# GRU cells with features on partitions, in 64x64 quarters of the TensorE array, and their results turned back to rows before the state enters

## The chip, the cores and the metric

The kernel runs on one core of a Trainium2 chip. The metric is the device time of one execution in microseconds (us), the median over several executions. The inputs lie in HBM when it starts, and the output has to be there when it ends. TensorE is called PE here, VectorE DVE, ScalarE ACT, GpSimd POOL, and SyncE SP.

## What is computed

Two graph layers over N = 4096 nodes with 64 features, sharing one sparse 4096 x 4096 matrix `adj`. Layer 0 has an "edge" and a "node" GRU cell on the normed features `h`, and adds both, scaled by the diagonal of `adj`. Layer 1 is a product with a matrix of weights that decay with the rank of an entry in its row.

```python
def gru_cell(x, h, w_ih, w_hh, b_ih, b_hh):
    gi = x @ w_ih.T + b_ih
    gh = h @ w_hh.T + b_hh
    ir, iz, inn = jnp.split(gi, 3, axis=1)
    hr, hz, hn = jnp.split(gh, 3, axis=1)
    r = jax.nn.sigmoid(ir + hr)
    z = jax.nn.sigmoid(iz + hz)
    n = jnp.tanh(inn + r * hn)
    return (1.0 - z) * n + z * h
# layer 0, with h = relu(layernorm(x)) and A = adj without its diagonal
node_support = concatenate([(A > 0) @ h, (A < 0) @ h], axis=1)
edge_output = gru_cell(node_support, h, w_ih_e, w_hh_e, b_ih_e, b_hh_e)
edge_support = gat(h, A, A, W_gat, a_gat)
node_output = gru_cell(edge_support, h, w_ih_n, w_hh_n, b_ih_n, b_hh_n)
x = x + d[:, None] * edge_output + d[:, None] * node_output
# layer 1, with h = relu(layernorm(x)); w = mask * 0.5 ** (how many of the row's entries follow)
x = x + w @ (h @ weight) + bias
```

## The kernel before

P = 128 partitions; the nodes are 32 "slots" of 128. `xs` and `h` hold rows: node on the partition, slot and feature beside it. The kernel has four stages.

**Streaming (0 to about 204 us).** SP loads `adj` in 64 tiles of 1 MB (128 x 2048). ACT writes their signs as one byte an entry, PE makes two products of every tile, `tile_products` and `mask_products`, into eight banks of PSUM `ps`, DVE counts entries, and POOL splits `h` into three bf16 parts.

**Change of phase (204 to 234 us).** ACT and DVE move the sums out of PSUM: into `X1` (support) and `Y` (attention), where a feature lies on a partition and the nodes along a row. PE counts the entries that follow (`count_behind`), from which ACT makes `room` (`make_room`, L388), DVE works out attention weights, PE spreads them over partitions (`spread_weights`), and DVE scales `Y` by them (`mix`, L653). PE turns `h` so that its features lie on partitions (`turn`), and ACT or DVE copy that into the upper half of `X1` (`turn_out`, L408).

**Loop (234 to 369 us).** It runs over 16 groups `g` of two slots. For a group PE makes the two cells (`cells_x`, `cells_y`): per slot a bf16 product with a row of biases (3 x 512), an f32 product with `gru_w` (128 x 448, the nodes as the stationary operand, so that the result has nodes on partitions) and one with `gate_w` (128 x 192). ACT makes both gates (`gates`, L419) and the tanh (L423), DVE what lies between and behind them (`candidates`, L662 and L664; `states`, L670 to L690, the new `xs` and its mean and variance), and POOL the norm of the new rows and its three bf16 parts (`norm`, L298 to L317, ten dependent steps). With these parts as the stationary operand PE makes the decayed products (`decayed`, 48 products of 128x64 by 512 a group; 2 slots). Their moving operand are decayed weights, which DVE codes (`code`, L610) and ACT, for one in four halves DVE, opens out into one of seven places (`weigh`, L400 and L618). A place is used again only once PE has used it (`weights_used`). All products of a pair with 64 columns go to the two halves of PSUM's partitions (c = 0 and 1).

The order on each engine is written out by hand. PE runs the cells three groups ahead:

```python
for g in range(GROUPS):
    pe.wait_ge(gru_p, GP * (g + 1))
    ...
    decayed(g, 0)
    if g + 3 < GROUPS:
        cells(g + 3)
    decayed(g, 1)
```

**End (369 to 382 us).** A product with the weight of layer 1 (`w1_s`), the sum with `xs`, to which POOL has added the bias, and the stores.

PE's helper `mm` (L750) records every product, so all of them have that line. An f32 product is two records in the trace, each with its own load of the stationary operand, a bf16 product is one.

## Time and profile before

| what | value |
|---|---|
| median of three runs | 385.26 us (384.89 to 387.81) |
| the profiled execution, its own time | 383.46 us |
| its span, first to last instruction | 381.6 us |
| PE busy | 356.0 us (93%) |
| DVE, ACT, POOL busy | 282.0, 259.4, 191.5 us |
| mean granted clock of PE | 0.984 |
| chain that ended last | PE 83%, DVE 8%, the rest 9% |

The profiled execution is 1.8 us below the median and takes 1.9 us more than its span. Times in a trace count from the start of the span. A matmul's row has start and duration, merged over neighbours of one kind; since matmuls are pipelined, the distance between starts tells what one costs, and the duration of a single one is longer. Where a row has brackets, they tell how long its engine had been idle and what it waited for.

### The profile page before, as it was taken

The numbers are of one execution on the slowest core, as the hardware profiler recorded it, in microseconds if no ns is written. First come the engines' busy times: TensorE is split into PE (matmuls) and PEld (weight loads), VectorE is DVE, ScalarE is ACT, GpSimd is POOL, SyncE is SP. The second block draws the span as 40 slices with busy tenths as digits, with TensorE's granted clock in tenths as the row PEclk, the third lists the DMA queues.
The fourth block names the chain that finished last, engine by engine and source line by source line (L and its number), as shares of the span: only waits on it lengthen the run. The fifth ranks groups of instructions, "written<-read, shape, count | busy, mean of one in ns | idle before, by whom it ended". The sixth has DMA issues, their size and how long they took to land.

```text
span 381.6 us, 6968 instructions
## 1 busy us (share of the span) xinstructions
PE 356.0 (93%) x2412; PEld 182.1 (48%) x2414; DVE 282.0 (74%) x701; ACT 259.4 (68%) x268; POOL 191.5 (50%) x386
## 2 busy tenths in 40 slices
PE   2899999999999999999999895989999999999891
PEld 0455555555555555555557462444444444444460
DVE  2578777777777777777777577699988878888831
ACT  4658787768766768667668974758776677777600
POOL 6374555443644335443410017497666666566850
PEclk9999999999999999999999997999999999999997
DMA  7999998999999999999932000000000000000003
GB/s 284 363 420 378 346 362 345 363 352 352 343 343 361 349 357 338 343 351 359 343 145 57 0 2 0 2 1 0 3 0 2 2 2 0 2 0 2 0 2 117
DMA packets 11621, 70.52 MB, mean 185 GB/s; under 512 B 2103, under 2 KB 2494, under 8 KB 3390
## 3 DMA queue, kind: packets, MB, share of 16 engines
q1 hardware_dynamic: 11576, 70.03, 49.2%
q8 instruction: 20, 0.33, 0.4%
q14 instruction: 19, 0.16, 0.1%
q10 hardware_dynamic: 6, 0.00, 0.0%
HBM read 68.46 MB, written 1.05 MB: 182 GB/s over the span
## 4 chain that ended last, share of the span: by engine, by line
PE 83%; DVE 8%; issue 2%; ACT 2%; POOL 1%; DMA 1%; SPq 0%; ACTq 0%; DVEq 0%
PE ps L750 83%; DVE signs L610 2%; DMA tiles<-in_adj 1%; ACT counts L400 1%; DVE xs L680 1%; DVE dd_t L674 1%; DVE dd_t L672 1%; DVE signs L618 1%; DVE dd_t L670 1%; DVE rz_t L676 0%; DVE tiles L653 0%; ACT room_t L388 0%; DVE counts L618 0%; DVE moments L684 0%; DVE mean_var L690 0%
## 5 line engine op out<-in xcount | busy, mean ns | idle before, releaser
L348 ACT ACTIVATE signs<-tiles 128x2048 fp8e4<-128x2048 f32 x64 | 121.8, 1904 | 45.0 <-DVE tiles L549 39.5
L750 PE MATMUL ps<-signs,stage_b 128*64 128x512 fp8e4 (+1 forms) x1092 | 132.9, 380 | 2.2 <-DVE signs L618 2.2
L750 PE MATMUL ps<-tiles,h 128*64 128x512 f32 x512 | 124.2, 600 | 8.0 <-DVE tiles L549 6.9
L750 PEld LDWEIGHTS ps<-signs,stage_b 128*64 128x64 bf16 x1092 | 73.7, 110 | 72.1 <-issue 35.4
L750 PEld LDWEIGHTS ps<-tiles,h 128*64 128x64 f32 x512 | 44.3, 138 | 48.9 <-issue 42.0
L498 DVE TENSOR_SCALAR signs<-signs 128x1024 uint16<-128x1024 uint16 x64 | 28.0, 438 | 38.1 <-PE ps L750 37.8
L247 POOL TENSOR_TENSOR stage_b<-h,ones 128x64 bf16<-128x64 f32 x32 | 16.4, 512 | 77.0 <-PE ps L750 73.1
L513 DVE TENSOR_TENSOR signs<-room_t,signs 128x1024 uint16<-128x1024 uint16 x64 | 47.0, 735 | 0.0
L400 ACT ACTIVATE signs<-signs,flag_off 128x2048 int16<-128x2048 uint8 x20 | 39.6, 1993 | 6.6 <-DVE tiles L618 5.0
L610 DVE TENSOR_TENSOR signs<-room_t,signs 128x1024 uint16<-128x1024 uint16 x64 | 42.5, 699 | 1.8 <-ACT room_t L388 1.7
L298 POOL TENSOR_TENSOR rs_nm<-mean_var,consts_t 128x2 f32<-128x2 f32 x16 | 9.4, 589 | 51.9 <-DVE mean_var L690 51.9
L750 PE MATMUL ps<-counts,stage_b 128*64 128x512 bf16 x228 | 29.3, 407 | 5.2 <-POOL stage_b L317 4.2
L750 PE MATMUL ps<-gru_w,tiles 128*128 128x448 f32 x64 | 32.7, 592 | 0.0
L517 DVE TENSOR_SCALAR room_t<-signs 128x1024 uint16<-128x1024 uint16 x64 | 30.4, 474 | 0.1
L502 DVE TENSOR_SCALAR signs<-signs 128x1024 uint16<-128x1024 uint16 x64 | 29.7, 464 | 0.1
L400 ACT ACTIVATE counts<-signs,flag_off 128x2048 int16<-128x2048 uint8 x14 | 27.7, 1993 | 0.0
L419 ACT ACTIVATE rz_t<-ps 128x512 f32<-128x512 f32 x16 | 9.6, 597 | 26.4 <-PE ps L750 24.0
L400 ACT ACTIVATE tiles<-signs,flag_off 128x2048 int16<-128x2048 uint8 x13 | 25.8, 1991 | 0.0
L750 PE MATMUL ps<-tiles,stage_b 128*64 128x512 bf16 x216 | 25.2, 380 | 0.0
L300 POOL TENSOR_TENSOR rs_nm<-rs_nm,consts_t 128x2 f32<-128x2 f32 x16 | 23.8, 1486 | 1.3
L750 PEld LDWEIGHTS ps<-counts,stage_b 128*64 128x64 bf16 x228 | 13.4, 116 | 18.5 <-issue 7.5
L339 ACT ACTIVATE h<-xs,rs_nm 128x64 f32<-128x64 f32 x32 | 12.3, 431 | 13.3 <-POOL rs_nm L235 13.2
(125 smaller groups left out, 418.5 us busy)
## 6 DMA issues: line engine op xcount, KB each, us to landing
tiles<-in_adj SPq DMA_DIRECT2D x64, 1024.0 KB, 5.2
out<-xs SPq DMA_DIRECT2D x4, 256.0 KB, 2.0
xs<-in_x SPq DMA_DIRECT2D x1, 960.0 KB, 7.4
tiles<-tiles SPq DMA_DIRECT2D x4, 128.0 KB, 2.4
xs<-in_x SPq DMA_DIRECT2D x1, 64.0 KB, 2.1
signs<-in_win SPq DMA_DIRECT2D x1, 48.0 KB, 3.9
gru_w<-in_wie SPq DMA_DIRECT2D x1, 32.0 KB, 9.2
gru_w<-in_whe SPq DMA_DIRECT2D x1, 32.0 KB, 8.7
```

Of the source, the lines that this page charges most:

```text
L247: pool.tensor_tensor(hi, hs, ones[:, 0:F], ALU.mult).then_inc(staged, 1)
L300: pool.tensor_tensor(rs, rs, c_half, ALU.pow).then_inc(gru_p, 1)
L339: act.activation(h[:, it * 2 + b, :], xs[:, it * 2 + b, :], ACT.Relu, bias=rs_nm[:, 1, b:b + 1], scale=rs_nm[:, 0, b:b + 1]).then_inc(h_re ...
L348: act.activation(signs[:, it * (2 * N) + u * TW:it * (2 * N) + (u + 1) * TW].bitcast(FP8), tiles[:, u * TW:(u + 1) * TW], ACT.Sign, accum_ ...
L400: act.activation(places[n % DEPTH], codes[:, n * TW:(n + 1) * TW], ACT.Relu, bias=flag_off[:, :], scale=float(UNIT)).then_inc(weighed, 1)
L419: act.activation(rz[:, :, :, :], A, ACT.Sigmoid).then_inc(gru_a, 1)
L498: dve.tensor_scalar(half_of(n), half_of(n), ONE_BITS * 257, None, ALU.bitwise_and).then_inc(stripped, 1)
L502: dve.tensor_scalar(half_of(n), half_of(n), TO_MARK, None, ALU.mult).then_inc(marked, 1)
L513: dve.tensor_tensor(half_of(n), room_of(half), half_of(n), ALU.add).then_inc(lane_coded, 1)
L517: dve.tensor_scalar(room_of(half), half_of(n), (FLAG - 1) * 257, None, ALU.bitwise_and)\
L610: dve.tensor_tensor(half, room_pairs[:, v * (TW // 2):(v + 1) * (TW // 2)], half, ALU.add).then_inc(coded, 1)
L750: return pe.matmul(dst, lhsT, rhs, start=start, stop=stop, skip_group_check=True)
```

## The change

The cells now run over 8 units `u` of four slots, with features on partitions throughout. `unit_slots` picks slots so that a unit is 256 neighbouring columns of `X`, `Y` and the turned state `HT`, in each half of the partitions. `cells_mm` makes four products for every part of a gate: weights 64x64 stationary, 256 nodes moving, one in each quarter of the array (rows: which half of the nodes; columns: edge or node cell), in banks 4 to 7. A unit takes 24 such products (r and z from the state, r and z from the inputs, hidden part, input part). Biases enter ACT's and DVE's instructions per partition (`cell_b`) rather than through a product. The second gate is made as one minus z by a negative scale. DVE multiplies it with the tanh (`states`, one instruction), PE turns this product and the factor back to rows and adds edge and node in the same product, with `both` as moving operand (`to_rows`, 8 products of 128x128 by 64 a unit), and DVE adds the state there: `new_rows`, x + d (A - (B - 2) h).

`turn` makes 64-column halves, DVE copies two of its results and ACT the two others; PE turns all of `h` before the loop; ACT's table for the sigmoid is loaded after all of `room`; the four SBUF-to-SBUF copies of `X1` by SP and the row of biases go. The biases are read from HBM with the feature on the partition. The order of slots in `code`, `weigh`, `norm` and `decayed` follows `unit_slots`; banks 0 to 3 and the count of decayed products stay as they are.

```diff
-GV, GA, GP = 12, 2, 10
+GV, GA, GP = 15, 3, 10
...
-            for n, b in enumerate((bie, bhe, bin_, bhn)):
-                sp.dma_start(bias_in[:, n * G:(n + 1) * G], b.rearrange("(a n) -> a n", a=1)).then_inc(bias_loaded, 16)
+            for rows, at, b in ((slice(0, F), 0, bie), (slice(0, F), 3, bhe), (slice(F, P), 0, bin_), (slice(F, P), 3, bhn)):
+                sp.dma_start(cell_b[rows, at:at + 3], b.rearrange("(c p) -> p c", p=F),
+                             allow_slow_non_contiguous=True).then_inc(bias_loaded, 16)
...
-            for b in range(Q):
-                sp.wait_ge(moved, b + 1)
-                sp.dma_start(X1[0:F, chunk(2 * b + 1)], X1[F:P, chunk(2 * b)]).then_inc(shifted, 16)
...
-            act.activation(table_call[:, :], c_eps, ACT.Sigmoid)
             for c in range(5, NCH):
                 make_room(c)
+            act.activation(table_call[:, :], c_eps, ACT.Sigmoid)
+            act.wait_ge(bias_step, 2)
+            turn_out(2)
+            turn_out(3)
...
+            def gates(u):
+
+                act.wait_ge(gru_pe, 2 * u + 1)
+                if u:
+
+                    act.wait_ge(gru_v, (u - 1) * GV + 5)
+                act.activation(r, A_r, ACT.Sigmoid, bias=cell_b[:, 0:1]).then_inc(gru_a, 1)
+                act.activation(z, A_z, ACT.Sigmoid, bias=cell_b[:, 6:7], scale=-1.0).then_inc(gru_a, 1)
...
+            def candidates(u):
+
+                dve.wait_ge(gru_pe, 2 * u + 2)
+                dve.wait_ge(gru_a, u * GA + 1)
+                dve.scalar_tensor_tensor(out=nn, in0=A_hid, scalar=cell_b[:, 5:6], in1=r, op0=ALU.add, op1=ALU.mult)\
+                    .then_inc(gru_v, 1)
+                dve.wait_ge(gru_v, u * GV + 1)
+                dve.tensor_tensor(nn, nn, A_in, ALU.add).then_inc(gru_v, 1)
+
+            def states(u):
+                dve.wait_ge(gru_a, u * GA + 3)
+                dve.tensor_tensor(dd, z, nn, ALU.mult).then_inc(gru_v, 1)
...
+            def new_rows(u):
+                dve.wait_ge(rows_out, u + 1)
+                scale = rows_of(u, diag[:, :].rearrange("p (s f) -> p s f", f=1)).to_broadcast((P, 2, 2, F))
+                x1 = rows_of(u, xs)
+                dve.scalar_tensor_tensor(out=h_rows, in0=B_rows, scalar=-2.0, in1=rows_of(u, h), op0=ALU.add, op1=ALU.mult)\
+                    .then_inc(gru_v, 1)
+                dve.wait_ge(gru_v, u * GV + 4)
+                dve.tensor_tensor(rows_t, A_rows, h_rows, ALU.subtract).then_inc(gru_v, 1)
...
+            for u in range(UNITS):
+                if u + 1 < UNITS:
+                    new_rows(u + 1)
+                    weigh(8 * u + 7)
+                if u + 2 < UNITS:
+                    candidates(u + 2)
+                    for n in range(3):
+                        code(8 * u + 16 + n)
+                    states(u + 2)
+                    code(8 * u + 19)
+                if u + 1 < UNITS:
+                    weigh(8 * u + 11)
+                if u + 2 < UNITS:
+                    for n in range(4, 8):
+                        code(8 * u + 16 + n)
...
+            def cells_mm(u, bank, at, e_in, n_in, e_w, n_w, first):
+
+                b, k = divmod(u, 2)
+                cols = slice(b * BANK + k * W2, b * BANK + (k + 1) * W2)
+                for c in range(2):
+                    rows = slice(c * F, (c + 1) * F)
+                    mm(ps[0:F, bank + c, at:at + W2], cell_w[rows, e_w:e_w + F], e_in[rows, cols], first)
+                    last = mm(ps[F:P, bank + c, at:at + W2], cell_w[rows, n_w:n_w + F], n_in[rows, cols], first)
+                return last
...
+                pe.wait_ge(gru_a, (u - 1) * GA + 2)
+                gates_state(u)
+                gates_in(u)
+                pe.wait_ge(gru_v, (u - 1) * GV + 5)
+                hidden(u)
+                inputs(u)
+
+            def to_rows(u):
+
+                pe.wait_ge(gru_v, u * GV + 3)
+                for n in range(4):
+                    mm(ps[:, Q + 3, n * F:(n + 1) * F], dd_t[:, n * P:(n + 1) * P], both[:, :], True, True)
+                    last = mm(ps[:, Q + 3, W2 + n * F:W2 + (n + 1) * F], z_t[:, n * P:(n + 1) * P], both[:, :], True, True)
+                last.then_inc(rows_out, 1)
...
+            for u in range(UNITS):
+                pe.wait_ge(gru_p, GP * (2 * u + 1))
...
+                decayed(u, 0)
+                if u + 1 < UNITS:
+                    to_rows(u + 1)
+                if u + 2 < UNITS:
+                    cells(u + 2)
+                decayed(u, 1)
+                pe.wait_ge(gru_p, GP * (2 * u + 2))
+                decayed(u, 2)
+                decayed(u, 3)
```

Where the instructions stand: first PE in the change of phase, from the spreading of the attention weights (`ident,stat`) to the last cells before the loop. Before the change:

```order
L750 MATMUL ps<-ident,stat 64x128 x8
L750 MATMUL ps<-gate_w,tiles 128x192 x2
L750 MATMUL ps<-ident,stat 64x128 x8
L750 MATMUL ps<-bias_rows,ones 128x512
L750 MATMUL ps<-gru_w,tiles 128x448
L750 MATMUL ps<-bias_rows,ones 128x512
L750 MATMUL ps<-gru_w,tiles 128x448
L750 MATMUL ps<-gate_w,tiles 128x192 x2
L750 MATMUL ps<-ident,stat 64x128 x16
L750 MATMUL ps<-ident,h 128x128 x8
```

After it (`cell_w` are the cells' weights, `both` the moving operand of `to_rows`):

```order
L750 MATMUL ps<-tiles,cell_w 64x256 x8
L750 MATMUL ps<-ident,stat 64x128 x8
L750 MATMUL ps<-tiles,cell_w 64x256 x16
L750 MATMUL ps<-ident,stat 64x128 x24
L750 MATMUL ps<-both,dd_t 128x64
L750 MATMUL ps<-both,z_t 128x64
```

The cells of the first unit (8 and 16 products) now stand around the first spreading, and `to_rows` stands between the last spreading and the first decayed product.

Second, ACT in the same phase, from the exponential (`stat`) to the first tanh. Before the change:

```order
L429 ACTIVATE stat<-stat 128x64
L432 ACT_TABLE_LOAD
L432 ACTIVATE table_call<-consts_t 128x2
L388 ACTIVATE room_t<-ps,full_room 128x512 x3
L400 ACTIVATE counts<-signs,flag_off 128x2048
L408 ACTIVATE tiles<-ps 64x4x128 x2
L400 ACTIVATE counts<-signs,flag_off 128x2048
L419 ACTIVATE rz_t<-ps 128x512
L400 ACTIVATE tiles<-signs,flag_off 128x2048
L423 ACTIVATE nn_t<-nn_t 128x256
```

After it:

```order
L424 ACTIVATE stat<-stat 128x64
L387 ACTIVATE room_t<-ps,full_room 128x512 x3
L429 ACT_TABLE_LOAD
L429 ACTIVATE table_call<-consts_t 128x2
L405 ACTIVATE tiles<-ps 128x512 x2
L399 ACTIVATE counts<-signs,flag_off 128x2048
L413 ACTIVATE r_t<-ps,cell_b 128x512
L414 ACTIVATE z_t<-ps,cell_b 128x512
L399 ACTIVATE counts<-signs,flag_off 128x2048
L418 ACTIVATE nn_t<-nn_t,cell_b 128x512
```

The table load moved behind `room_t`, and the copies of the turned state (L405) stand ahead of the first opened weights; the gates are two instructions of 512 elements.

Third, DVE from the last two `mix` to the first statistics. Before the change:

```order
L653 TENSOR_TENSOR tiles<-tiles,ps 128x512 x2
L670 TENSOR_TENSOR dd_t<-h,nn_t 128x256
L672 TENSOR_TENSOR dd_t<-dd_t,rz_t 128x256
L674 TENSOR_TENSOR dd_t<-dd_t,nn_t 128x256
L676 TENSOR_TENSOR rz_t<-dd_t 128x128
L680 SCALAR_TENSOR_TENSOR xs<-rz_t,diag,xs 128x64 x2
L684 BN_STATS moments<-xs 128x6 x2
L690 BN_AGGR mean_var<-moments 128x2 x2
```

After it:

```order
L656 TENSOR_TENSOR dd_t<-z_t,nn_t 128x512
L643 TENSOR_TENSOR tiles<-tiles,ps 128x512 x2
L600 TENSOR_TENSOR signs<-room_t,signs 128x1024 x2
L608 TENSOR_SCALAR tiles<-signs 128x2048
L667 SCALAR_TENSOR_TENSOR r_t<-ps,h 128x256
L670 TENSOR_TENSOR nn_t<-ps,r_t 128x256
L672 TENSOR_TENSOR nn_t<-nn_t,diag 128x256
L674 TENSOR_TENSOR xs<-xs,nn_t 128x2x128
L681 BN_STATS moments<-xs 128x6 x2
L684 BN_AGGR mean_var<-moments 128x2 x2
```

Between the first product of a gate with the tanh (L656) and the first new rows (L667) stand two `mix`, two codes and one opened half of weights (L608).

## Rows read from the trace of the kernel before

**Rows 1.** The page: PE's granted clock in 40 slices of 9.54 us.
```profile
PEclk9999999999999999999999997999999999999997
```

**Rows 2.** Stages: stretch, its us, then each engine's busy us (instructions), PE's granted clock.
```profile
225.00:240.00 15.00, 10.82 (x48) 5.27 (x47) 10.63 (x29) 9.30 (x9) 10.03 (x19) 0.77 0.00 0
260.00:300.00 40.00, 39.54 (x268) 18.38 (x268) 35.20 (x82) 30.15 (x25) 26.57 (x47) 1.00 0.00 1
```

**Rows 3.** Groups by form, 243 to 361 us: operation, count | busy us, mean ns | idle before.
```profile
L610 DVE TENSOR_TENSOR signs<-room_t,signs 128x1024 uint16<-128x1024 uint16 x53 | 34.9, 699 | 0.0
L400 ACT ACTIVATE signs<-signs,flag_off 128x2048 int16<-128x2048 uint8 x17 | 33.6, 1991 | 1.4 <-PE ps L750 1.4
...
L618 DVE TENSOR_SCALAR signs<-signs 128x2048 uint16<-128x2048 uint8 x7 | 8.5, 1218 | 0.0
...
L419 ACT ACTIVATE rz_t<-ps 128x512 f32<-128x512 f32 x13 | 7.8, 598 | 26.3 <-PE ps L750 24.0 <-DVE xs L680 2.3
...
L664 DVE TENSOR_TENSOR nn_t<-nn_t,ps 128x256 f32<-128x256 f32 x13 | 5.5, 420 | 0.4
```

**Rows 4.** Timeline of PE, one group of the loop: start us, us, engine, line, operation.
```profile
267.35 0.38 PE L750 MATMUL ps<-bias_rows,ones 3*128 3x512 bf16 x1
...
270.72 2.78 PE L750 MATMUL ps<-counts,stage_b 128*64 128x512 bf16 x24
...
276.02 0.38 PE L750 MATMUL ps<-bias_rows,ones 3*128 3x512 bf16 x1
```

**Rows 5.** Timeline of all engines, change of phase.
```profile
203.69 1.95 PE L750 MATMUL ps<-score_w,tiles 128*128 128x4 f32 x16
...
209.96 1.27 ACT L388 ACTIVATE room_t<-ps,full_room 128x512 uint8<-128x512 f32 x2 [1.95 <-remote]
...
211.94 1.28 ACT L432 ACT_TABLE_LOAD   x1
...
213.35 1.83 ACT L388 ACTIVATE room_t<-ps,full_room 128x512 uint8<-128x512 f32 x3
...
216.37 0.69 DVE L653 TENSOR_TENSOR tiles<-tiles,ps 128x512 f32<-128x512 f32 x1 [0.47 <-PE ps L750]
...
222.36 1.97 PE L750 MATMUL ps<-ident,stat 128*64 128x128 f32 x32
...
227.33 0.30 DVE L690 BATCH_NORM_AGGREGATE mean_var<-moments 128x2 f32<-128x6 f32 x2
...
227.71 0.55 POOL L298 TENSOR_TENSOR rs_nm<-mean_var,consts_t 128x2 f32<-128x2 f32 x1 [33.82 <-DVE mean_var L690]
...
233.86 5.33 PE L750 MATMUL ps<-counts,stage_b 128*64 128x512 bf16 x24 [4.18 <-POOL stage_b L317]
```

**Rows 6.** Groups by form, 205 to 243 us, loads of the stationary operand.
```profile
L750 PEld LDWEIGHTS ps<-ident,stat 128*64 128x64 f32 x64 | 3.4, 136 | 1.2 <-ACT room_t L388 0.8 <-issue 0.4
```

**Rows 7.** Timeline of all engines, end of the loop.
```profile
354.94 0.55 POOL L298 TENSOR_TENSOR rs_nm<-mean_var,consts_t 128x2 f32<-128x2 f32 x1 [0.84 <-DVE mean_var L690]
...
355.96 1.22 DVE L618 TENSOR_SCALAR signs<-signs 128x2048 uint16<-128x2048 uint8 x1
...
357.23 1.49 PE L750 MATMUL ps<-signs,stage_b 128*64 128x512 bf16 x12 [1.76 <-DVE signs L618]
...
358.44 1.21 DVE L618 TENSOR_SCALAR signs<-signs 128x2048 uint16<-128x2048 uint8 x1
...
363.21 0.43 POOL L317 TENSOR_TENSOR stage_b<-rest,stage_b 128x128 bf16<-128x128 f32 x1
...
369.25 3.84 PE L750 MATMUL ps<-w_s,tiles 128*128 128x128 f32 x32
```

**Rows 8.** Timeline of PE near the start: the only product of 64x64 form.
```profile
12.16 0.60 PE L750 MATMUL ps<-signs 64*64 64x192 f32 x4
...
22.86 1.92 PE L750 MATMUL ps<-tiles,h 128*64 128x512 f32 x8
```

**Rows 9.** Timeline of DVE near the start, waiting for the fifth tile.
```profile
21.60 0.29 DVE L549 TENSOR_TENSOR tiles<-tiles,offdiag 128x128 f32<-128x128 f32 x1 [2.42 <-DMA tiles<-in_adj]
```

More of the change, by code:

```diff
@@ L152, in fast_layers @@
-        places += [signs[:, s * N:(s + 1) * N].bitcast(I16) for s in range(3)]
+                  tiles[:, 3 * TW:3 * TW + TW // 2].bitcast(I16), tiles[:, 3 * TW + TW // 2:4 * TW].bitcast(I16)]
+        places += [signs[:, s * N:(s + 1) * N].bitcast(I16) for s in order[0:3]]
         DEPTH = len(places)
@@ L704, in _ @@
[L704 removed]
+            code(10)
+            code(11)
             states(1)
[L706 to L723 removed]
+            for n in range(12, 16):
+                code(n)
@@ L834, in _ @@
             score(3)
+            pe.wait_ge(moved_y, 2)
+            turn(1)
             pe.wait_ge(moved_y, Q)
```

426 lines of the change are left out of this document (181 added, 245 removed).

## The prediction, made before the changed kernel had run

> **What bounds the kernel now.** I read the stages first. In a 40 us stretch of the loop PE is busy 39.5, DVE 35.2, ACT 30.2, POOL 26.6 [rows 2]: PE sets the pace. One group starts its cells at 267.35, its decayed products at 270.72, the next cells at 276.02 [rows 4]: cells cost 3.37 us, 48 decayed products 5.30 us. The loop goes from 233.86 to 369.25 [rows 5, 7], 135.4 us. Of these 16 x 5.30 = 84.8 are decayed products and 13 x 3.37 = 43.8 cells (three groups' cells stand ahead of it); 6.8 are left. 2.7 of them are the first 24 products, which take 5.33 us where rows 4 has 24 in about 2.65: PE had idled 4.18 us for POOL [rows 5], and the granted clock of 225 to 240 is 0.77, so part of it ran at 1.2 GHz, the rest at 2.4 [rows 2]; on the page this is the one slice with a 7 [rows 1]. 4.1 us are waits, the last being 1.76 us for a half opened on DVE [rows 7].
>
> **The loop's work on PE.** The loop keeps all decayed products. Its cells become 6 times `cells` (units 2 to 7) and 7 times `to_rows` (units 1 to 7).
> - `cells` is 24 f32 products of 64x64 by 256 nodes, 48 records. The nearest row with halves of the array side by side has 32 records with 128 moving columns in 1.97 us, 0.0616 each, with two halves at work [rows 5]. Twice the columns, but four quarters instead of two halves, is the same 0.0616: 48 x 0.0616 = 2.96, say 3.0 us. No row shows four quarters together; the only 64x64 row has one quarter alone, 4 records of 192 columns in 0.60, 0.15 each [rows 8]. At that rate without any overlap, 256 columns would be 0.20 and `cells` 9.6 us; with two at a time it is 48 x 0.123 = 5.9. I take four, since the halves overlap fully in rows 5, and keep 5.9 as a rival; 9.6 would need that the halves stop overlapping too, which rows 5 speaks against.
> - `to_rows` is 8 f32 products with 128x128 stationary and 64 moving columns: 16 records. With 4 moving columns 16 such records take 1.95 us [rows 5], so the stationary operand sets them: 2.0 us. It can't be less than that row.
> - Sum: 6 x 3.0 + 7 x 2.0 = 32.0 against 43.8: **-11.8 us**.
>
> The Trainium skill, page "TensorEngine Tiling (Array Packing)", section "Tiling Modes", says that 64x64 gives four independent tiles that load and multiply in parallel, which would give the 3.0; nothing in this trace shows it for four.
>
> **Is another engine late then?** A unit of PE becomes 10.6 + 3.0 + 2.0 = 15.6 us. ACT: six opened halves of 1.99 and three instructions of about 0.6 [rows 3], 13.7. DVE: 8 codes of 0.70, 2 opened halves of 1.22, three of 128x512 at 0.69 [rows 3, 5], four of 128x256 at 0.44 (0.42 [rows 3] and a link), statistics 2 x 0.48 (two pairs; a pair ends 0.48 after its inputs, by the 0.30 and 0.35 us instructions of which rows 5 has the second): 5.6 + 2.4 + 2.1 + 1.8 + 1.0 = 12.9. POOL: two norms; the first norm before goes from 227.71 to PE's start at 233.86 [rows 5], 6.15 us, so 12.3. All fit in 15.6. The chain through them: the unit starts at T; PE 2.65 and `to_rows` 2.0, DVE new rows and the first pair's statistics 2.3, POOL 6.2, or 7.4 with an opened half of DVE beside it: T + 14.4 at most, the next unit needs it at T + 15.6. So the norm stays covered by 1.2 us or more while cells stand in the unit.
>
> **End of the loop.** Unit 6 has no cells: PE is through after 10.6 + 2.0 = 12.6. DVE, with nothing to code, opens its three halves (n = 55, 59, 61) right behind the new rows, on top of POOL's norm. The last norm before shows that case: three to four such halves (355.96 to 358.44, three starts) and the norm goes from 354.94 to 363.64 [rows 7], 8.7 us instead of 6.15. So unit 7 starts at 2.65 + 2.0 + 2.3 + 0.1 + 8.7 = 15.8 to 16.1 after unit 6: a wait of 3.5 us. The last pair's norm takes 6.9 (one half beside it), to 23.0; PE wants it at 16.1 + 5.3 = 21.4: 1.6 more. Waits 5.1 instead of 4.1, and the slow start of 2.7 stays: **+1.0 us**. Behind the loop all is as before; POOL's bias add follows its last norm as before and PE needs it only after 5.3 us more.
>
> **The change of phase.** Times in the old trace's clock. PE makes a further `turn` ahead of the counts' columns, 16 records at 0.0616 = 1.0 us, so `room` 3 and 4 end at 211.2 + 1.1 = 212.4 (209.96 + 1.27 [rows 5]), the exponential at 213.0, the three last `room` at 0.61 each with a wait of 0.4 for PE's last count at 215.25. Only now the table: 1.28 and its call 0.2, 216.75. ACT copies two turned banks (0.6 each by L419's row [rows 3]): 217.95. PE's `hidden(0)` needs their banks. With `gates_in` and `inputs` it is 32 records, 1.97: 219.9. ACT opens half 0 until 219.95, gates until 221.15, half 1 until 223.15, tanh 223.75. DVE's 2 x 0.69 in between are hidden. Then DVE: `states` 0.7 to 224.45, two `mix` 1.4, two codes 1.4, one opened half 1.22 and links 0.1: 228.6. PE's `to_rows(0)`, 224.5 to 226.5, is hidden behind those. New rows 4 x 0.44 = 1.75, first pair 0.5: 230.85. POOL 6.15: 237.0. Before, it was 233.86 [rows 5]: **+3.1 us**. The opened half 3 and the codes stand ahead of the new rows in DVE's order, and ACT's halves 0 and 1 ahead of gates and tanh; these are what is queued ahead of the chain. PE idles some 6.5 us there (`cells(1)` ends near 230.4), more than the 4.18 after which the clock was down, so the first products run slow as before.
>
> **Start and streaming: 0.** Biases are read in pieces of four bytes (4 x 192) and the weights in rows of 768 bytes; the fifth tile stands behind them. DVE had waited 2.42 us for that tile and got it at 21.60, PE uses it at 22.86 [rows 8, 9]: 1.0 us of cover once DVE is through its 0.29. Above that, each us is paid. A row of before for such pieces is missing; bounds 0 to 1 us, and I take 0. Biases no longer made by POOL, ACT's one DMA and SP's four copies are off PE's path and gain nothing.
>
> **Sum**: -11.8 + 1.0 + 3.1 = -7.7 us. From the profiled 383.46 this is 375.8; the median is 1.8 higher, 385.26 - 7.7 = **377.6 us**. About 1% (3.9 us) is what a measurement of this kernel can tell from no change.
>
> **Rivals.**
> 1. *Only two quarters work at a time* (the two halves of rows write the same partitions of PSUM, or share the way of the moving operand). `cells` 5.9: loop 6 x 5.9 + 14.0 = 49.4, +5.6; 32 records ahead of the first gates +2.0, so +5.1; end +1.0: +11.7, **397 us**, slower. It decides from 0.087 us a record on: there 48 records are 4.15, and (6 + 0.67) x 1.15 takes up the 7.7. For it: no row shows row halves together. Against it: column halves overlap fully.
> 2. *Loads of the stationary operand are not hidden between quarters.* A 64-column f32 load lasts 0.136 [rows 6]. If each set of four had it in front (12 sets of 0.246 + 0.136), `cells` is 4.6: loop -2.2, phase +4.2, end +1.0: +3.0, **388 us**, no change within 1%. Against: in rows 5 the loads hide at 0.0616 a record. The Trainium skill, page "TensorE: Matmul & The Clock Gate", section "Part 3: Packing small matmuls — row/col tiling", says that a load overlaps running products only if their row groups differ; by that rule the two column quarters of a half would not hide theirs. The trace disagrees for column halves: all loads of rows 6 are in one row group.
> 3. *The chain DVE, POOL sets the unit.* It has 1.2 us of cover in the worst of my cases. If DVE starts new rows late (codes of 0.70 grow while POOL works) and a unit takes 16.5, five units cost 4.5, and the start as much as 1: **383 us**, no change. For: DVE has little air, 35.2 of 40 before.
> 4. *Start and end come cheaper* (no 5.1 us of waits, slow clock shorter): -4: **374 us**.
>
> **How the numbers follow.** Forecast 0.63 (own range 374 to 381), rival 1 0.13, rival 2 0.07, rival 3 0.11, rival 4 0.06. Range 373 to 389: it takes in rivals 2, 3, 4 and leaves out rival 1 and some strays. Faster by over 1%: 0.63 + 0.06 = 0.69; within: 0.18; slower: 0.13.
>
> **What would show it.** Spacing of the `tiles,cell_w` records: 48 in 3.0 us (rival 1: near 6; rival 2: 4.6). `to_rows` 2.0. First decayed product near 237 with 6 us of PE's idle time before it on POOL. Starts of units 15.6 apart; 16.5 and a wait of PE for POOL within units 1 to 5 is rival 3. Last unit: PE waits about 3.5 and 1.6 for POOL. Streaming ends at 203.7 as before; later than 204.7 would prove the loads wrong.

## The result and the profile after

The changed kernel takes **371.11 us** (median of four, 370.94 to 373.43) against 385.07 of the kernel before beside it: ratio 0.964, 95% interval 0.958 to 0.969. The forecast was 377.6 with a range of 373 to 389: the sign was right, the size by 6.5 us too small. The profiled execution took 371.08 us, its span is 369.4 against 381.6.

The page after: the engines' busy times, then POOL and the granted clock in 40 slices, here of 9.2 us.

```profile
PE 341.2 (92%) x2796; PEld 186.4 (50%) x2798; DVE 265.8 (72%) x629; ACT 257.7 (70%) x256; POOL 191.2 (52%) x379
...
POOL 6134554346443534354430000849797897887850
PEclk9999999999999999999999998889999999999996
```

PE has 14.8 us less to do and idles 28.2 us instead of 25.6. Three slices with an 8 stand where there was one with a 7 [rows 1].

Timeline of PE after: end of streaming, first decayed products and a whole unit of the loop.

```profile
204.58 1.95 PE L750 MATMUL ps<-score_w,tiles 128*128 128x4 f32 x16
...
237.69 5.33 PE L750 MATMUL ps<-counts,stage_b 128*64 128x512 bf16 x24 [6.05 <-issue]
...
245.23 2.82 PE L750 MATMUL ps<-tiles,cell_w 64*64 64x256 f32 x48
247.98 2.78 PE L750 MATMUL ps<-tiles,stage_b 128*64 128x512 bf16 x24
...
258.46 0.43 PE L750 MATMUL ps<-both,dd_t 128*128 128x64 f32 x2
...
260.39 2.82 PE L750 MATMUL ps<-tiles,cell_w 64*64 64x256 f32 x48
```

From start to start: `cells` 2.75 us (245.23 to 247.98), 96 decayed products 10.48 (to 258.46), `to_rows` 1.93 (to 260.39). A unit is 15.16 us, where two groups took 17.34 before [rows 4].

Timeline of PE and POOL after, end of the loop; it answers to [rows 7].

```profile
337.51 2.76 PE L750 MATMUL ps<-tiles,stage_b 128*64 128x512 bf16 x24
...
346.09 0.19 PE L750 MATMUL ps<-ones_f,excess 128*1 128x1 f32 x2 [1.95 <-POOL stage_b L320]
...
351.73 4.08 PE L750 MATMUL ps<-signs,stage_b 128*64 128x512 bf16 x36 [0.15 <-POOL stage_b L320]
...
357.04 3.84 PE L750 MATMUL ps<-w_s,tiles 128*128 128x128 f32 x32
```

```profile
339.02 0.20 POOL L301 TENSOR_TENSOR rs_nm<-mean_var,consts_t 128x2 f32<-128x2 f32 x1 [1.43 <-DVE mean_var L684]
339.29 2.40 POOL L303 TENSOR_TENSOR rs_nm<-rs_nm,consts_t 128x2 f32<-128x2 f32 x1
...
343.24 1.29 POOL L314 TENSOR_TENSOR stage_b<-h_s,ones 128x128 bf16<-128x128 f32 x1
344.60 0.43 POOL L316 TENSOR_TENSOR rest<-h_s,stage_b 128x128 f32<-128x128 f32 x1
...
345.61 0.43 POOL L320 TENSOR_TENSOR stage_b<-rest,stage_b 128x128 bf16<-128x128 f32 x1
345.99 0.20 POOL L301 TENSOR_TENSOR rs_nm<-mean_var,consts_t 128x2 f32<-128x2 f32 x1
346.27 0.72 POOL L303 TENSOR_TENSOR rs_nm<-rs_nm,consts_t 128x2 f32<-128x2 f32 x1
```

The waits are 1.95 and 0.15 us. The next to last norm takes 7.0 us (339.02 to 346.04), with three halves opened on DVE beside it (from 339.31, 340.43 and 342.97), and two of its instructions are three times as long as their like: pow (L303) 2.40 against 0.72, a copy (L314) 1.29 against 0.43. The last norm takes 5.7 us (345.99 to 351.68), with one half beside it (347.81).

By stages, in the profiled executions before and after: the streaming ends at 203.69 and 204.58 (+0.89), the change of phase takes 30.17 and 33.11 (+2.94), the loop 135.39 and 119.35 (-16.04), the end 12.35 and 12.36. Together -12.2, the difference of the spans.

### The profile page after: what moved, and what is told of

Same layout as the page of the kernel before. It is cut to its first block, busy times and chain, and to the rows that moved or that the text cites. A ratio compares the mean times of both kernels' runs of the same rounds, so it can differ in the third digit from the quotient of the medians.

```text
span 369.4 us, 7622 instructions
## 1 busy us (share of the span) xinstructions
PE 341.2 (92%) x2796; PEld 186.4 (50%) x2798; DVE 265.8 (72%) x629; ACT 257.7 (70%) x256; POOL 191.2 (52%) x379
## 3 DMA queue, kind: packets, MB, share of 16 engines
HBM read 68.60 MB, written 1.05 MB: 189 GB/s over the span
## 4 chain that ended last, share of the span: by engine, by line
PE 82%; SPq 4%; POOL 3%; ACT 3%; issue 3%; DMA 2%; DVE 1%; ACTq 0%; POOLq 0%
PE ps L750 82%; SPq L202 2%; DMA tiles<-in_adj 2%; ACT counts L399 1%; POOL rs_nm L303 1%; SPq L196 1%; POOL h_s L307 1%; ACT signs L351 1%; SPq L188 1%; SPq L204 0%; SPq L191 0%; POOL stage_b L314 0%; ACT L429 0%; ACT tiles L405 0%; POOL stage_b L318 0%
## 5 line engine op out<-in xcount | busy, mean ns | idle before, releaser
L750 PEld LDWEIGHTS ps<-signs,stage_b 128*64 128x64 bf16 x1092 | 71.9, 110 | 73.0 <-issue 36.0
L750 PEld LDWEIGHTS ps<-tiles,h 128*64 128x64 f32 x512 | 42.8, 138 | 50.7 <-issue 43.3
L600 DVE TENSOR_TENSOR signs<-room_t,signs 128x1024 uint16<-128x1024 uint16 x64 | 46.8, 777 | 0.7 <-ACT room_t L387 0.7
L505 DVE TENSOR_TENSOR signs<-room_t,signs 128x1024 uint16<-128x1024 uint16 x64 | 46.9, 733 | 0.0
L750 PE MATMUL ps<-tiles,cell_w 64*64 64x256 f32 x384 | 24.0, 395 | 1.6 <-ACT tiles L405 1.6
L303 POOL TENSOR_TENSOR rs_nm<-rs_nm,consts_t 128x2 f32<-128x2 f32 x16 | 22.5, 1406 | 1.3
L267 POOL TENSOR_TENSOR rest<-h,stage_b 128x64 f32<-128x64 f32 x32 | 18.9, 591 | 2.5
```

The source lines that it names most:

```text
L267: pool.tensor_tensor(rest[:, 0:F], hs, hi, ALU.subtract).then_inc(staged, 1)
L303: pool.tensor_tensor(rs, rs, c_half, ALU.pow).then_inc(gru_p, 1)
L505: dve.tensor_tensor(half_of(n), room_of(half), half_of(n), ALU.add).then_inc(lane_coded, 1)
L600: dve.tensor_tensor(half, room_pairs[:, v * (TW // 2):(v + 1) * (TW // 2)], half, ALU.add).then_inc(coded, 1)
L750: return pe.matmul(dst, lhsT, rhs, start=start, stop=stop, skip_group_check=True)
```

## The experiments

Each kernel ran beside the kernel before on one chip. "Phase" below is the time from the first score product to the first decayed product (changed kernel 33.11), "loop" that from there to the products of layer 1's weight (119.35), both from the profiled execution. The chips and executions differ by about 1 us, so effects of that size are read from stages, and the changed kernel ran once more as control.

**changed_again**, no edit.

> The changed kernel as it is, for comparison with the three kernels that run beside it on the same chip: 371.1 us, ratio to the kernel before 0.964, 33.1 us from the first score product to the first decayed product.

370.20 us, ratio 0.958 (0.954 to 0.963); phase 33.10, loop 118.33. The 1.0 us less in the loop is in its slow start: 24 products in 4.67 instead of 5.33 us. This term scatters, from 4.2 to 5.3 us in the runs below that leave it alone, and the `to_rows` behind it goes from 1.93 to 2.28 us with it. Three other terms scatter too, in kernels whose edit does not touch them:

- The streaming ends between 204.23 and 205.91 us in the fifteen profiled executions with an unchanged start.
- In end_crowded, end_act, start_bias, combo_plain and combo_warm the clock fell earlier, near 212 us (granted 0.83 to 0.88 from 205 to 215, where the others have 1.00), and where nothing in the phase was edited it is 34.5 to 34.6 us instead of 33.1.
- The 24 products behind PE's last longer wait take 2.78 us in most runs, but 4.08 in norm_alone and 4.45 in warm_three.

### Why the end of the loop cost less than forecast

**end_crowded**: one half more on DVE beside the next to last norm.

```diff
+            dve.tensor_scalar(HT[:, 0:TW // 2].bitcast(U16), codes[:, half_at(59) * TW:(half_at(59) + 1) * TW], float(UNIT),
+                              -float(UNIT * FLAG), ALU.mult, ALU.add).then_inc(stripped, 1)
             weigh(2 * S - 3)
```

> The changed kernel with one more half opened on VectorE beside the next to last normalisation, into a place that nobody reads, right behind half 59: four instead of three. Theory A (each opened half adds its own length, as in the prediction's row of 8.7 us with four beside it): the normalisation grows from 7.0 to about 8, TensorE's wait for it from 1.95 to about 3, the time by about 1.1 us to 372. Theory B (no effect of VectorE on GpSimd): no change, 371.1.

Timeline of PE in this run.

```profile
348.35 0.19 PE L752 MATMUL ps<-ones_f,excess 128*1 128x1 f32 x2 [2.99 <-POOL stage_b L320]
348.47 4.47 PE L752 MATMUL ps<-counts,stage_b 128*64 128x512 bf16 x24
352.77 2.76 PE L752 MATMUL ps<-tiles,stage_b 128*64 128x512 bf16 x24
```

The wait grew by 1.04 us and the norm to 8.1 us (340.23 to 348.30): theory A. The 8.7 us of [rows 7] stand beside four halves too, not three; these are all of them in the kernel before, on DVE:

```profile
355.96 1.22 DVE L618 TENSOR_SCALAR signs<-signs 128x2048 uint16<-128x2048 uint8 x1
357.10 1.42 DVE L618 TENSOR_SCALAR tiles<-signs 128x2048 uint16<-128x2048 uint8 x1
358.44 1.21 DVE L618 TENSOR_SCALAR signs<-signs 128x2048 uint16<-128x2048 uint8 x1
360.13 1.23 DVE L618 TENSOR_SCALAR counts<-signs 128x2048 uint16<-128x2048 uint8 x1 [0.47 <-PE ps L750]
```

That norm is still 0.6 longer than the one with four here; 0.36 of it is its first instruction (0.55 instead of 0.19 us), beside two codes of DVE. A second effect came on top: behind the longer wait the first 24 products took 4.47 us instead of 2.78, at a granted clock of 0.63 (348.4 to 353.0). The median of 373.49 us is 2.4 above the changed kernel's, on another chip; the profiled execution also had the longer phase (34.45), so the 2.4 are not the end's alone.

**end_quiet**: halves 59, 61 and 63 held back behind the norms.

```diff
+                if u + 2 == UNITS:
+                    dve.wait_ge(gru_p, (GROUPS - 1) * GP)
                 if u + 1 < UNITS:
                     weigh(8 * u + 11)
...
+            dve.wait_ge(gru_p, GROUPS * GP)
             weigh(2 * S - 3)
```

> The changed kernel with one difference on VectorE: halves 59, and then 61 and 63, are opened only when GpSimd's next to last and last normalisation are done, so only half 55 is opened beside the next to last one. Theory A (VectorE's opened halves stretch GpSimd's small operations): in the changed kernel the next to last normalisation took 7.0 us with three opened halves beside it, its pow 2.40 us against 0.72 in the last normalisation, one copy 1.29 against 0.43; without two of the three it falls to 5 to 6 us, the last one from 5.7 to 4.6, TensorE's two waits of 1.95 and 0.15 us fall to 1 or less together, and the time falls by 1 to 2 us, to 369 to 370. Theory B (the normalisation is as long whatever VectorE does): both stay at 7.0 and 5.7, the late halves 59 and 61 are waited for besides, and the time grows by up to 1 us.

PE's wait for the norm fell from 1.95 to 0.63 us, but the time is 372.06. The next to last norm took 5.7 us; the last stayed at 5.5, with half 59 now beside it. Timelines of DVE and POOL:

```profile
350.86 1.23 DVE L608 TENSOR_SCALAR signs<-signs 128x2048 uint16<-128x2048 uint8 x1 [4.25 <-POOL stage_b L320]
352.00 5.54 DVE L608 TENSOR_SCALAR counts<-signs 128x2048 uint16<-128x2048 uint8 x1
```

```profile
350.97 5.49 POOL L328 TENSOR_TENSOR xs<-xs,bias 128x2048 f32<-128x2048 f32 x1
```

The last half took 5.54 us instead of 1.23, beside POOL's bias add, which itself took 5.49 instead of 4.53 (in the changed kernel), and PE waited 2.64 us for it. The interference goes both ways. Theory A held for the next to last norm, and its gain was lost at a place that neither theory named.

**end_act**: ACT, which has idle time there, opens 59, 61 and 63 instead.

```diff
-            return n % 4 == 3 or n == 2 * S - 3
+            return n % 4 == 3 and n < 2 * S - 5
```

> The changed kernel with the last halves on the other engine: ScalarE opens 59, 61 and 63, and VectorE opens none after 55. Theory A (each half that VectorE opens adds about 1.05 us to what GpSimd does beside it, as one more half did in the run with four, and in the run with the halves held back the loss came from the half beside GpSimd's bias add, 5.54 us instead of 1.23): the next to last normalisation takes 5.4 to 5.9 us, the last one 4.3 to 4.7, TensorE waits 0.6 us or less for them together and not for a half, and the stretch from the first decayed product to the last stage is 1.3 to 2 us shorter than the changed kernel's 119.35. Theory B (ScalarE, at 2.0 us a half against 1.2, is late with the last four): TensorE waits for a half, and the stretch is as long or longer.

Timelines of PE and POOL:

```profile
344.86 0.19 PE L746 MATMUL ps<-ones_f,excess 128*1 128x1 f32 x2 [0.64 <-POOL stage_b L320]
...
355.46 3.84 PE L746 MATMUL ps<-w_s,tiles 128*128 128x128 f32 x32
```

```profile
344.77 0.19 POOL L301 TENSOR_TENSOR rs_nm<-mean_var,consts_t 128x2 f32<-128x2 f32 x1
345.04 0.72 POOL L303 TENSOR_TENSOR rs_nm<-rs_nm,consts_t 128x2 f32<-128x2 f32 x1
...
348.98 0.43 POOL L320 TENSOR_TENSOR stage_b<-rest,stage_b 128x128 bf16<-128x128 f32 x1
```

Norms of 5.7 (339.10 to 344.80) and 4.6 us, one wait of 0.64. The loop is 116.38: 3.0 less, of which 1.46 are waits, and 1.3 are the scatter of the slow start (0.97) and of the `to_rows` behind it (0.35). 369.09 us, theory A. A norm of two slots without any DVE half beside it is 4.6 us, with one 5.7, with three 7.0, with four 8.1: by the distance between starts a half by itself adds 0.9 to 1.1, and the first two of the three, which stand back to back, add 1.5.

### Why the cells cost less than forecast

**cells_by_half** and **cells_diagonal**: the same products in other orders. In the first all of one row half come ahead of the other:

```diff
+                for c in range(2):
+                    cells_half(u, c, Q, 0, HT, HT, WHE, WHN, True)
+                    cells_half(u, c, Q, W2, HT, HT, WHE + F, WHN + F, False)
+                    cells_half(u, c, Q, 0, X, Y, WIE, GAT, False)
+                    last = cells_half(u, c, Q, W2, X, Y, WIE + F, GAT + F, False)
```

> The changed kernel with the cells' products in another order: all that read row half 0 of the array first, then all of row half 1 (once for the gates, once for the rest). Theory A (four quarters work at once because neighbours in the queue go to different quarters): neighbours now meet the same quarter, half of the products lose their partner, and the 48 records take 4.1 to 5.5 us instead of 2.75; six units and the slow one give 379 to 388 us. Theory B (the quarters overlap however the queue is ordered, or the records are issued at 0.0573 us each and nothing overlaps): 2.75 us and 371 us.

```diff
+                for side in range(2):
+                    for c in range(2):
+                        rows = slice(c * F, (c + 1) * F)
+                        if (c + side) % 2 == 0:
```

> The changed kernel with each four products of the cells in another order: the two on the diagonal of the array's quarters first (rows 0 with columns 0, rows 64 with columns 64), then the other two, where the changed kernel takes both of one row half first. Theory A (what counts is that the four that follow one another go to four different quarters; grouped by half the 48 records took 3.73 us): 2.75 us as before, 371 us. Theory B (a weight load is hidden only behind a product of the other row half): some of the loads are uncovered in the changed kernel and covered here, and the 48 records fall below 2.75 us, at most to 2.56, six quarters' streams of 0.43.

Timelines of PE, by half and then diagonal:

```profile
244.20 3.73 PE L750 MATMUL ps<-tiles,cell_w 64*64 64x256 f32 x48
247.87 2.78 PE L750 MATMUL ps<-tiles,stage_b 128*64 128x512 bf16 x24
```

```profile
243.70 2.82 PE L750 MATMUL ps<-tiles,cell_w 64*64 64x256 f32 x48
246.46 2.78 PE L750 MATMUL ps<-tiles,stage_b 128*64 128x512 bf16 x24
```

By half, 48 records take 3.67 us from start to start instead of 2.75, six times 0.92 = 5.5 us in all, and the kernel takes 376.38 us, 5.3 more. (Its profiled execution also has 1.7 us at the end of the loop for a low clock, 24 products in 4.47, and a slow start that is 1.0 shorter.) So theory B of that run is out: the order decides, and it is good where the four products that follow one another go to four different quarters. It is less than the 4.1 to 5.5 that I expected: twelve pairs at the 2.75 / 6 = 0.46 us of a set of four are 5.5, and 4.1 if pairs overlap at the three seams between the halves. Why it is 3.67 stays open. The diagonal order gives 2.76 and 371.28 us: in sets of four, the row half of a neighbour makes no difference. The rule of the Trainium skill, page "TensorE: Matmul & The Clock Gate", section "Part 3: Packing small matmuls — row/col tiling", that a load hides only behind products of another row group, would have the two orders differ; the rows don't show it. By half, though, all neighbours are of one row half and write to one bank of PSUM, so loads left uncovered, or the bank, are rivals for its 0.92 us that no run here separates from the lost partners.

### The change of phase

**table_late**: ACT's two copies ahead of its table load, the first half behind the gates, the second behind the tanh.

```diff
+            turn_out(2)
+            turn_out(3)
             act.activation(table_call[:, :], c_eps, ACT.Sigmoid)
             act.wait_ge(bias_step, 2)
-            turn_out(2)
-            turn_out(3)
             act.wait_ge(degrees, 1)
+            gates(0)
             weigh(0)
-            gates(0)
+            candidates(0)
             weigh(1)
-            candidates(0)
```

> The changed kernel with ScalarE's order changed at the change of phase: the two copies of turned features come ahead of the load of the sigmoid's table, and the first opened half comes behind the first gates. Theory A (the chain to the first decayed product runs through the table load of 1.28 us, the two copies and TensorE's products that wait for them): TensorE's products start 1.3 us earlier, and the first decayed product comes 31.8 to 32.4 us behind the first score product instead of 33.11; time down by 0.7 to 1.3. Theory B (the chain runs through VectorE's products and codes): 33.1 as before.

Phase 32.07 (204.74 to 236.81), 1.04 less, 369.07 us: theory A. The chain did run through ACT, as the forecast had it. Three moves were made at once, and which of them paid is not separated. Only 1.04 us came out because others stand close behind: PE's cells now waited 0.29 us for the first `mix`, and the gates 0.73 us for PE.

**norm_alone**: half 3 behind the new rows, codes 8 to 11 behind the first norm.

```diff
+            new_rows(0)
             weigh(3)
-            new_rows(0)
-            code(8)
-            code(9)
             candidates(1)
-            code(10)
-            code(11)
             states(1)
+            dve.wait_ge(gru_p, GP)
+            for n in range(8, 12):
+                code(n)
```

> The changed kernel with VectorE's order changed at the change of phase: half 3 is opened behind the new rows of unit 0, and codes 8 to 11 wait until the first normalisation is done, with the second unit's candidates and states ahead of them. Theory A (VectorE's half of 1.22 us delays the new rows, and its codes stretch GpSimd's four small copies from 0.43 to 0.75 us and its pow from 0.72 to 1.23): new rows 0.8 us earlier, the normalisation 6.45 us down to 4.7, the first decayed product 30.5 to 31.2 us behind the first score product instead of 33.11, if VectorE makes up the postponed codes in its idle time. Theory B (it can't, at 36.5 of 40 us busy): TensorE waits for halves in the first two units, and the time is as before or longer.

Timeline of PE:

```profile
236.74 4.47 PE L749 MATMUL ps<-counts,stage_b 128*64 128x512 bf16 x24 [4.60 <-issue]
...
245.82 1.09 PE L749 MATMUL ps<-tiles,cell_w 64*64 64x256 f32 x16 [0.80 <-DVE nn_t L670]
```

Phase 31.64 (from 205.10), 1.47 less: new rows 0.7 earlier, the norm 5.7 instead of 6.4 with its four copies at 0.43. But the loop is 120.49: PE now waits 0.80 us for DVE, which works off eight codes first (238.95 to 244.90), and 370.86 us is no gain. Part of the longer loop is the scatter named above, 4.08 instead of 2.78 us behind the last wait. Both theories had a part; DVE has no room for a delay there.

**warm_36**, **warm_three**, **warm_sized**: products of constants where PE idles, so that it isn't idle (36 ahead of the first decayed product; 13, 13 and 56 in the three idle stretches; 7, 7 and 30). From warm_sized:

```diff
+            for n in range(7):
+                mm(ps[0:F, 3, :], ones[:, 0:F], later[:, None, :].to_broadcast((P, 4, P)), True, True)
             to_rows(0)
             cells(1)
             pe.wait_ge(mixed, Q)
+            for n in range(30):
+                mm(ps[0:F, n % Q, :], ones[:, 0:F], later[:, None, :].to_broadcast((P, 4, P)), True, True)
```

> The changed kernel with 36 products of constants (64 weights, 512 columns, bf16) put on TensorE where it idles for 6.05 us ahead of the first decayed product; their results are overwritten and nothing reads them. Theory A (the 24 decayed products behind the idle stretch ran at the lower clock, 5.33 us against 2.76, because TensorE had been idle): with the engine busy the first 24 take 2.8 to 3.5 us and the stretch from there to the last stage falls from 119.35 by 1.8 to 2.6 us, unless the 36 products last past the end of the normalisation, which costs what they run over. Theory B (the low clock there has another cause than the idle time, since the cells' products ahead of it ran at it too): the first 24 stay at 5.3, no gain.

> The changed kernel with products of constants in all three idle stretches of TensorE at the change of phase: 13 ahead of the first unit's hidden products, 13 ahead of its rows, 56 ahead of the first decayed product, sized by 0.11 us each. In the run with 36 ahead of the decayed products alone the clock was low from 226.7 us on already, the 36 took 7.9 us and ran past the normalisation by 2.6. Theory A (the clock falls because of the two idle stretches of 1.58 and 1.54 us before): it stays high, the rows of unit 0 take 1.93 us instead of 2.28, the first 24 decayed products 2.8 instead of 5.33, and the time falls by 2.5 to 3. Theory B (it falls at about 226.7 whatever these stretches hold): the 56 products take 12 us at 0.22 each and the first decayed product comes 6 to 7 us late, of which 2.6 come back; the time grows by 3.5 to 4.5.

> The run with products of constants in TensorE's three idle stretches again, now sized by what they took there, 0.215 us each: 7, 7 and 30 of them instead of 13, 13 and 56. Theory A (the clock stayed at full speed in that run from 217 to 250 us, so what is left is to let the normalisation end first): the first decayed product comes 33 us behind the first score product as in the changed kernel or up to 0.4 less, the first 24 take 2.8 to 2.9 us instead of 5.33, and the time falls by 2.3 to 2.9 us. Theory B (other work in place of idle time doesn't help, since the clock fell for what TensorE did earlier): it falls again with the shorter fill, first 24 at 4.5 or more, time within 0.5 of the changed kernel.

Stages of warm_three and of the changed kernel run again (columns as in [rows 2]; the granted clock is the number behind POOL's):

```profile
227.00:240.00 13.00, 13.00 (x104) 7.70 (x102) 12.83 (x28) 8.27 (x7) 7.01 (x12) 1.00 0.00 1
240.00:250.00 10.00, 10.00 (x78) 6.00 (x80) 1.20 (x3) 2.00 (x1) 3.68 (x9) 1.00 0.01 2
```

```profile
227.00:240.00 13.00, 5.57 (x66) 3.24 (x67) 12.76 (x27) 7.63 (x6) 7.63 (x13) 0.82 0.01 1
240.00:250.00 10.00, 10.00 (x106) 6.21 (x104) 4.91 (x15) 4.12 (x4) 5.51 (x12) 0.89 0.01 2
```

Timeline of PE in warm_sized:

```profile
230.27 6.66 PE L750 MATMUL ps<-later,ones 128*64 128x512 bf16 x30
237.29 2.78 PE L750 MATMUL ps<-counts,stage_b 128*64 128x512 bf16 x24 [0.36 <-POOL stage_b L320]
```

The first two overfilled the gap: I had taken 0.11 us a product from the decayed ones, of which two go to different column halves side by side, while mine all go to one half and take 0.215 to 0.22. The kernels took 371.90 and 376.24 us. In warm_three the clock stayed at 1.00 from 217 to 250 us, as in warm_sized and combo_best, while every kernel without such products in all three stretches has a fall between 212 and 237 us (combo_warm's, near 212, comes before them). Which idle stretch makes it fall is not shown: in warm_36 it fell near 226.5, with two idle stretches of 1.6 and 1.5 us before, and in changed_again, with the same two, it stayed at 1.00 until 234 and fell in the 7 us of idle time. In warm_sized the first 24 take 2.78 us, the loop 116.44 and the profiled execution 367.54 us, 3.05 less than the control's. Yet the median is 370.38, no gain: the six executions go from 367.5 to 372.1, and only the lowest was profiled. The clock does not explain that: the mean granted clock was 0.992 in the one of 367.54 and 0.991 in those of 370.83 and 370.08. What does stays open.

### The start

**start_spread** and **start_bias**: 13 loads (cell weights, layer 1's, biases), or the four of biases alone, one behind each of the later reloads of tiles.

```diff
-            for rows, at, b in ((slice(0, F), 0, bie), (slice(0, F), 3, bhe), (slice(F, P), 0, bin_), (slice(F, P), 3, bhn)):
-                sp.dma_start(cell_b[rows, at:at + 3], b.rearrange("(c p) -> p c", p=F),
-                             allow_slow_non_contiguous=True).then_inc(bias_loaded, 16)
...
+            for it in range(1, 5):
+                for u in range(RING):
...
+                    if at < len(late):
+                        late[at]()
```

> The changed kernel with the 13 loads of cell weights and biases taken from ahead of the first tile's reload and issued one behind each of 13 later reloads; GpSimd's two steps on the biases move behind its ninth pass. Theory A (the loads ahead of the first reload, 0.6 to 1.8 us each on the queue, made that reload late, 17.35 us against 13.49 before, and VectorE's wait for the fifth tile 3.90 instead of 2.42): the first reload is issued near 13, the streaming ends 0.9 us earlier or more, at 203.7 or below instead of 204.58, and the time falls by 0.9 or more. Theory B (the first seconds of transfers are bound elsewhere): the wait moves to a later tile, the streaming ends at 204.6, time 371.1.

> The same for the four bias loads alone (0.66, 0.65, 0.71, 0.63 us to issue; before 0.38, 0.23, 0.25, 0.25): one behind each of the first four reloads, the cell weights stay. If the biases' slow issue is what made the streaming 0.89 us later than in the kernel before: it ends near 203.7. If the cell weights' loads (1.42 and 1.80 us where the queue was full) are: it stays at 204.6 and only the other run changes it.

Timeline of DVE at the start in the changed kernel, then in start_spread:

```profile
11.75 0.35 DVE L476 BATCH_NORM_STATS2 moments<-xs 128x6 f32<-128x64 f32 x2 [4.89 <-DMA xs<-in_x]
...
22.94 0.29 DVE L541 TENSOR_TENSOR tiles<-tiles,offdiag 128x128 f32<-128x128 f32 x1 [3.90 <-DMA tiles<-in_adj]
```

```profile
12.57 0.35 DVE L491 BATCH_NORM_STATS2 moments<-xs 128x6 f32<-128x64 f32 x2 [5.34 <-DMA xs<-in_x]
```

And in changed_again, whose start is that of the changed kernel:

```profile
12.47 0.35 DVE L476 BATCH_NORM_STATS2 moments<-xs 128x6 f32<-128x64 f32 x2 [5.42 <-DMA xs<-in_x]
```

The reload came at 11.1 instead of 17.4 us and the 3.90 us wait for the fifth tile went. But the rest of `x` arrived 0.8 us later, PE's second tile began at 15.07 instead of 14.08, and the streaming ended at 205.07. With the biases alone moved the wait was 4.28 us and the end 205.27. Neither theory is shown: `x` is as late in changed_again without any edit (12.47), and both ends lie within the 204.23 to 205.91 us of kernels with an unchanged start. What the loads cost at the end of the streaming can't be read from one execution each. The medians, 369.35 and 370.49, stand within what chips differ by.

### The effects together

**combo_plain** is end_act and table_late, **combo_best** adds 2, 7 and 30 products of constants.

> The changed kernel with the last halves on ScalarE and with ScalarE's copies ahead of its table load. They touch different stretches, so 1.5 and 1.0 us should add: about 368.6, ratio to the kernel before 0.957 to 0.958. If the first one's gain was the clock's, 369.6.

> Those two and 2, 7 and 30 products of constants. If all three effects add: 366.0, ratio 0.951. If the clock falls all the same: 368.6 as without them.

> The changed kernel with the last halves on ScalarE (3.0 us less from the first decayed product to the last stage when alone, 1.0 of it the clock's), ScalarE's copies ahead of its table load (1.04 us less) and the three stretches of products of constants. If the effects add and the clock stays high: 371.1 less 1.5, 1.0 and 2.7, about 366. If the clock falls all the same: about 372.

On one chip the changed kernel took 370.20, combo_plain 368.52 and combo_best **366.27 us**, ratio to the kernel before 0.947 (0.943 to 0.952): 3.9 us below the changed kernel. combo_best has a phase of 32.02, a loop of 114.79 and its first 24 in 2.78; combo_plain 33.59 (with the early fall of the clock), 116.91 and 4.91. Here the constant products are worth 2.25 us in the median (365.2 to 366.8 over six), and 2.12 in the profiled loops, which is what the first 24 gained. (combo_plain's early fall and a streaming that ended 1.59 us later in combo_best cancel between these two executions.) Unlike warm_sized it has one wait of 0.63 us at the end of the loop instead of 1.93 and 0.15; whether that is why it scatters less was not shown. combo_warm, the same with the overfilled 13, 13 and 56, took 374.85.

## Why the prediction was wrong in size

By its steps, in the profiled executions: -12.4 us (383.46 to 371.08), of which -12.2 within the spans; forecast -7.7.

- **End of the loop, forecast +1.0, measured -1.6: the step that failed.** It is the term "waits 5.1 instead of 4.1". The 5.1 were 2.10 us of recorded waits, and 2.5 as the loop's time leaves them when its products, counted from start to start, are taken off: 2.6 too much. I used the 8.7 us norm of [rows 7] for three halves; that stretch holds four (355.96, 357.10, 358.44, 360.13; I counted three starts and wrote "three to four"). The norm beside three took 7.0: end_crowded shows the fourth at 1.05 us, and 0.6 more the old norm had by itself, 0.36 of it in its first instruction. The last norm was 5.7 and not 6.9, because the 6.15 us that I took for a norm left alone had codes of DVE beside it as well; end_act shows 4.6 for one alone. Against that, new rows and their statistics took 2.8 us instead of 2.4. The 4.1 of before were a remainder as well: 3.27 us of recorded waits (1.05, 0.46 and 1.76), the rest the start behind each wait and the first cells at the low clock. The mechanism, POOL's norm stretched by halves on DVE with PE waiting for it, was right; its size was not.
- **Cells, forecast 3.0, measured 2.75 each**: -1.5 over six. The 0.0616 us a record is the duration of the row in [rows 5] divided by 32; from start to start it is 1.89 us (222.36 to 224.25), 0.0591, which makes 2.84. Four quarters come to 0.0573. That they work together was right. That it depends on the order (cells_by_half) the prediction did not ask; that `cells_mm` has a good one was luck as far as the forecast goes.
- **`to_rows`, forecast 2.0, measured 1.93** (2.28 for the first, at the low clock): -0.15 over seven.
- **Decayed products, kept at 5.30 per 48, measured 5.24**: -1.0 over sixteen. Units of four slots change between tile forms half as often as groups of two did; a term that I had called unchanged.
- **Change of phase, forecast +3.1, measured +2.94**: right, with its chain through ACT (table_late), but partly by luck. Set back by the 0.89 us of the later streaming, the product of gate and tanh was done near 224.3, forecast 224.45. What DVE does from there to the new rows took 0.6 us less than forecast, and new rows, statistics and the norm (6.45 instead of 6.15) together about as much more. Other executions have 34.5 to 34.6 us for the phase instead of 33.11, with the early fall of the clock.
- **Start, forecast 0 (bounds 0 to 1), measured +0.89**: a value at the edge of its bounds. 0.27 are there before the first reload; the fifth tile's two products came late by 0.25 + 0.38 us more, and SP was busy with loads of 0.58 to 1.80 us until 17.35 us and not 13.49. That the loads are the cause is not shown: taking them away (start_spread) took the wait away and won nothing, and with an unchanged start the end of the streaming lies 0.5 to 2.2 us behind the one trace of before.
- **From profile to median, forecast +1.8, measured 0**: the execution profiled before was 1.6 us below the median of its four, the one after equals its own.

Sum of the misses: -2.6 -1.5 -0.15 -1.0 -0.2 +0.9 = -4.55, against -4.5 measured in the spans. The 0.2 us that the execution outside its span became shorter make it -4.7, and with the 1.8 of the last point it is the 6.5.

Of the rivals, the fourth came half true: the waits at the end were cheaper by 2.6 us, but the slow start stayed (5.33 us again). It had been given 0.06. Two quarters at a time (5.9) and uncovered loads (4.6) are excluded by 2.75. POOL and DVE did not set the unit: it was 15.16 us five times over, with no wait of PE. The range's lower end of 373 failed because its only cheap case held 4 us for waits, and gave nothing for the terms that were each 1 to 8% too high, or for the 1.8 us between profile and median.

## What to carry to other kernels

Small products in quarters of the array paid here with the four quarters in turn (2.75 us for 48 records) and less with one row half after the other (3.67): count sets of four and keep the order. Read a stretched row together with everything that stands beside it, count those instructions before using it for a case with fewer, and ask which idle engine could take them. The price of a wait of PE can be the low clock behind it as well, as with the 2.99 us of end_crowded (24 products in 4.47 instead of 2.78 us), and moving the wait or filling it can win twice; a gap filled too full costs every us it runs over. A single profiled execution also holds scatter of 1 to 2 us in several stages: repeat the unedited kernel before a difference of that size is given a cause, as the start shows.

## What was not expected of the hardware

- A half opened on DVE (128x2048, uint8 to uint16, 1.2 us) adds 0.9 to 1.1 us to POOL's work beside it (1.08 on pow and 0.88 on a copy, by the distance between starts); and beside POOL's bias add such a half took 5.54 us instead of 1.23.
- The 24 products behind a wait of 1.93 to 1.95 us took 2.78 us in eight runs, but 4.08 in norm_alone (1.93) and 4.45 in warm_three (1.94); behind 1.90 us in cells_by_half they took 4.47, as behind 2.99 in end_crowded. The length of the wait alone does not decide.
- The clock fell near 212 us in five executions in which PE had been busy without a longer pause (9.00 of 9 us from 205 to 214 in end_act, granted clock 0.87), where the others kept 1.00. Idle time right before is not the only thing that goes with a fall.
- One product of 64 weights and 512 columns takes 0.215 us where all go to one column half, and 0.11 where neighbours alternate.
